# Rotating raw query chunks: the norm factor as scale and bias of the exponential

## The chip, the cores and the metric

The kernel runs on all 8 cores of one Trainium2 chip. Each core holds four of the 32 sequences (256 tokens, two tiles of 128) and does the whole computation for them; the cores exchange nothing. The metric is the device time of the slowest core in microseconds, lower is better.

## The reference, cut to what matters

Two layers, each an attention and a feed-forward, over `x` of 32 x 64 x 256. The change lies in the attention of the first layer:

```
q = rms_norm((x @ wq).reshape(B, L, 16, 128), q_norm_w)      # per head: q * rsqrt(mean(q*q) + 1e-6) * w
k = rms_norm((x @ wk).reshape(B, L, 4, 128), k_norm_w)       # k_ctx the same, from the context
q = q * cos + rotate_half(q) * sin                           # k the same; k_ctx is not rotated
scores = einsum(q, [k_ctx, k]) / sqrt(128) + causal mask on k
out = softmax(scores) @ [v_ctx, v];  x = x + out @ wo
```

The factor `rsqrt(mean(q*q) + 1e-6)` is one number per token and head. In the scores' layout a row is a token of one head, so that the factor is one number per row of a block of scores.

## The kernel before, in words

The engines TensorE (PE), VectorE (DVE), ScalarE (ACT), GpSimd (POOL) and the DMA queue on SyncE (SP) each run one queue of steps in an order that is written out by hand; a step waits on semaphores that other steps raise. Nothing reorders at run time, so what stands behind a waiting step waits too.

In the first attention the projections come in 12 chunks of 128 tokens x 512 columns (`CHUNKS`, L63): chunks 0 and 5 are context keys, 1 and 6 the sequence's own keys, and 2, 3, 4, 7, 8, 9, 10, 11 the queries of units 0 to 7 (a unit is one token tile and one group of four heads). Chunk j goes through these steps:

- `project(j)` on PE (L1310) writes bank `q_ps[j % 2]`; from chunk 2 on it waits until `chunk_norm(j - 2)` has read that bank (L1315).
- `square(j)` on ACT: four squares with row sums into `ss`.
- `mean_squares(j)` on DVE (L942, L946): mean plus epsilon, 4 columns.
- `chunk_rms(j)` on POOL (L349, L354): the power of -0.5, into `rs`.
- `chunk_norm(j)` on DVE (L966, L974): bank times `rs`, into `qn[j % 2]`.
- `rope(j)` on DVE (L977, L983 to L985; not for context keys): `qn` times cosines into `qc`, its swapped halves times sines into `qs`. There is one `qc` and one `qs`, so it waits for `rope_add` of the rotated chunk before (L982).
- `rope_add(j)` on POOL (L362): the sum, into `qr`.
- `transpose_chunk(j)` on PE, `transposed_out(j)` on ACT.

Then, per unit u: `scores0` on PE into the one bank `s_ps` (it waits for the exponential of the unit before), `max0` on DVE (L988: row maxima, and L994 times -SCALE0 as bias), `exp0` on ACT (L599, L607: four exponentials with that bias, the constant SCALE0 and a row sum), `invert0` on DVE, `normalize` on POOL (L374), `transpose_probs` on PE, `probs_out` on ACT, `attend0` on PE, `attention_high` on ACT and `attention_low` on DVE (L1020, L1024), `project_out0` on PE. Between these stand steps for weights: `query_low`, `out_low` (both L940 on DVE), `query_fold`, `segment_mask`, `value_fold`, and on POOL `factor` (L381: one of seven additions).

DVE's order around the change is at L1171 to L1230. For example `mean_squares(10)`, `rope(9)`, `out_low(4)`, `chunk_norm(10)`, `max0(3)`, `out_low(5)`, `out_low(6)`, `out_low(7)`, `invert0(3)`, `rope(10)`, `attention_low(1)`. POOL's order, from chunk 2 on, is

```
chunk_rms(2) chunk_rms(3) rope_add(2) chunk_rms(4) rope_add(3) chunk_rms(5) rope_add(4) chunk_rms(6) rope_keys2
chunk_rms(7) rope_add(6) normalize(0) chunk_rms(8) rope_add(7) normalize(1) chunk_rms(9) factor(1) rope_add(8)
normalize(2) chunk_rms(10) factor(2) factor(3) rope_add(9) normalize(3) factor(4) chunk_rms(11) factor(5)
rope_add(10) factor(6) rope_add(11) factor(7) normalize(4) ...
```

On PE, `project(6)` stands ahead of `scores0(0)`, `keys2` and `transpose_chunk(3)`. On ACT, `exp0(3)` stands ahead of `transposed_out(8)`, `value_fold(1)` and `attention_high(1)`.

Of the kernel before, what the change touches and what calls it, by code (L numbers as in the profile page):

```python
# [21 lines left out]
P = 128  # L22
D = 256
CK = D // P
SEQ = 64
# [4 lines left out]
TT = TOK // P  # L30
SPT = P // SEQ
H = 16
G = 4
HPG = H // G
HD = 128
# [30 lines left out]
ROTATED = [j for j in range(NC) if CHUNKS[j][0] != "c"]  # L66
CHUNK_OF = {t * G + g: j for j, (kind, t, g) in enumerate(CHUNKS) if kind == "q"}
# [48 lines left out]
def program(nc, dram):  # L116
    with ExitStack() as ctx:
# [114 lines left out]
        ss, ms, rs = sb("ss", [P, 2, G]), sb("ms", [P, 2, G]), sb("rs", [P, 2, G])  # L232
        keysT2 = sb("keysT2", [P, TOK])
# [95 lines left out]
        def _(pool):  # L329
# [19 lines left out]
            def chunk_rms(j):  # L349

                pool.wait_ge(s["ms_done"], j + 1)
                if j >= 2:
                    pool.wait_ge(s["qn_done"], j - 1)
                pool.tensor_tensor(rs[:, j % 2], ms[:, j % 2], minus_half[:, 0:G], ALU.pow).then_inc(s["rs_done"], 1)  # L354
# [156 lines left out]
        def _(act):  # L511
# [87 lines left out]
            def exp0(u):  # L599
                b = u % 2  # L600
                act.wait_ge(s["arg_done"], u + 1)
                if u >= 2:

                    act.wait_ge(s["t_ready"], u - 1)
                    act.wait_ge(s["inv_done"], u - 1)
                for k in range(4):
                    last = act.activation(prob[:, b, k * P:(k + 1) * P], s_ps[:, k * P:(k + 1) * P], ACT.Exp,  # L607
                                          bias=s_bias[:, b, k:k + 1], scale=SCALE0, accum_out=s_sum[:, b, k:k + 1])
                last.then_inc(s["exp_done"], 1)
# [291 lines left out]
        def _(dve):  # L901
# [40 lines left out]
            def mean_squares(j):  # L942
                dve.wait_ge(s["sq_done"], j + 1)
                if j >= 2:
                    dve.wait_ge(s["rs_done"], j - 1)
                dve.tensor_scalar(ms[:, j % 2], ss[:, j % 2], 1.0 / HD, 1e-6, ALU.mult, ALU.add).then_inc(s["ms_done"], 1)  # L946
# [19 lines left out]
            def chunk_norm(j):  # L966
                dve.wait_ge(s["rs_done"], j + 1)
                if j >= 2 and CHUNKS[j - 2][0] == "c":

                    dve.wait_ge(s["tr_ready"], j - 1)  # L970
                elif j >= 2:

                    dve.wait_ge(s["rope_done"], ROTATED.index(j - 2) + 1)
                dve.tensor_tensor(qn[:, j % 2], q_ps[j % 2].rearrange("p (g d) -> p g d", g=G), along(rs[:, j % 2], 2, HD),  # L974
                                  ALU.mult).then_inc(s["qn_done"], 1)

            def rope(j):  # L977
                n, k, half = ROTATED.index(j), 1 if CHUNKS[j][0] == "s" else 0, HD // 2
                dve.wait_ge(s["qn_done"], j + 1)
                dve.wait_ge(s["tables_done"], 2)  # L980
                if n >= 1:
                    dve.wait_ge(s["radd_done"], n)  # L982
                dve.tensor_tensor(qc[:], qn[:, j % 2], along(cos_w[:, k], 1, G), ALU.mult)  # L983
                dve.tensor_tensor(qs[:, :, 0:half], qn[:, j % 2, :, half:], along(sin_w[:, k, 0:half], 1, G), ALU.mult)
                dve.tensor_tensor(qs[:, :, half:], qn[:, j % 2, :, 0:half], along(sin_w[:, k, half:], 1, G), ALU.mult  # L985
                                  ).then_inc(s["rope_done"], 1)

            def max0(u):  # L988
                b = u % 2
                dve.wait_ge(s["s_ready"], u + 1)  # L990
                settle(dve.tensor_reduce(s_max[:, b, 0:4], s_ps[:].rearrange("p (b k) -> p b k", b=4), AX, ALU.max))
                if u >= 2:
                    dve.wait_ge(s["exp_done"], u - 1)
                dve.tensor_scalar(s_bias[:, b, 0:4], s_max[:, b, 0:4], -SCALE0, None, ALU.mult).then_inc(s["arg_done"], 1)  # L994
# [180 lines left out]
            chunk_norm(2)  # L1175
            mean_squares(3)
            rope(2)
            chunk_norm(3)
            query_low(3)
            mean_squares(4)  # L1180
            rope(3)
            chunk_norm(4)
            segment_mask()
            mean_squares(5)
            rope(4)
# [11 lines left out]
            chunk_norm(7)  # L1197
# [7 lines left out]
            chunk_norm(8)  # L1205
            mean_squares(9)
            max0(2)
            rope(8)
            query_fold(1)
            chunk_norm(9)  # L1210
# [3 lines left out]
            rope(9)  # L1214
            out_low(4)
            chunk_norm(10)
# [5 lines left out]
            rope(10)  # L1222
# [3 lines left out]
            chunk_norm(11)  # L1226
            invert0(4)
            rope(11)
# [80 lines left out]
        def _(pe):  # L1309
            def project(j):  # L1310

                kind, t, g = CHUNKS[j]
                if j >= 2:

                    pe.wait_ge(s["qn_done"], j - 1)  # L1315
# [31 lines left out]
            def transpose_chunk(j):  # L1347
                if CHUNKS[j][0] == "c":
                    pe.wait_ge(s["qn_done"], j + 1)
                    src = qn[:, j % 2]  # L1350
                else:
                    n = ROTATED.index(j)
                    pe.wait_ge(s["radd_done"], n + 1)
                    src = qr[:, n % 2]
# [153 lines left out]
            def queries2(i):  # L1508
# [4 lines left out]
                if i >= 2:  # L1513

                    pe.wait_ge(s["rope2_done"], i - 1)
                    pe.wait_ge(s["nope_done"], i - 1)
                else:
                    pe.wait_ge(s["qn_done"], NC)
# [415 lines left out]
```

## Time and profile before

| | us |
|---|---|
| median of 3 runs | 194.42 (192.69 to 194.89) |
| span of the profiled execution, slowest core (core 3) | 192.2 |
| spans of its 8 cores | 186.3 to 192.2 |
| busy: PE, DVE | 156.0 (81%), 123.0 (64%) |
| busy: ACT, POOL | 102.4 (53%), 94.2 (49%) |

The span goes from the first to the last instruction of one core; the median run is 2.2 us above it. Busy shares are means over stages with different limits, so a share of 81% is not the share of any one stage. The first attention fills about 18 to 110 us.

### The profile page before, as it was taken

How to read it: one execution, taken by the hardware profiler on the slowest of the kernel's cores; microseconds unless marked ns; L12 is line 12 of the kernel's file. 1: busy time of each engine (PE TensorE's matmuls, PEld its weight loads, DVE VectorE, ACT ScalarE, POOL GpSimd, SP SyncE). 2: the span in 40 equal slices, each digit the busy share in tenths (PEclk: the TensorE clock that was granted, in tenths of full speed). 3: DMA queues.
4: the chain of work that ended last, by engine and by line, in shares of the span. 5: the costliest groups of instructions: out<-in, count | busy, mean ns of one | idle time of the engine just before them, and what ended most of it. 6: DMA issues, size and time to landing. Idle time of an engine off the chain costs nothing. (4 is left out here: it accounts for less than half of the span.)

```text
span 192.2 us, 3356 instructions; the slowest of 8 cores (186.3 to 192.2 us)
## 1 busy us (share of the span) xinstructions
PE 156.0 (81%) x1122; PEld 120.9 (63%) x1122; DVE 123.0 (64%) x254; ACT 102.4 (53%) x308; POOL 94.2 (49%) x93
## 2 busy tenths in 40 slices
PE   0226997796896993996998997399899999999994
PEld 0112574383875872687887965187677777777793
DVE  0703689899699899664853588704865571547761
ACT  2105787997686482337869548106385425416330
POOL 1206436665768967796569798703622250022000
PEclk9999999999999997599999999759999999999999
DMA  5769999229941241343800060000000000000001
GB/s 159 99 131 345 300 320 260 82 75 352 332 173 43 70 113 47 94 189 129 349 2 3 0 218 3 0 2 0 0 3 0 3 0 0 3 2 0 3 1 54
DMA packets 10896, 19.03 MB, mean 99 GB/s; under 512 B 1200, under 2 KB 7664, under 8 KB 10496
## 3 DMA queue, kind: packets, MB, share of 16 engines
q1 hardware_dynamic: 10304, 18.39, 29.9%
q10 hardware_dynamic: 576, 0.43, 1.6%
q8 instruction: 9, 0.15, 0.3%
q14 instruction: 7, 0.06, 0.1%
HBM read 18.56 MB, written 0.26 MB: 98 GB/s over the span
## 5 line engine op out<-in xcount | busy, mean ns | idle before, releaser
L374 POOL TENSOR_TENSOR prob<-prob,s_inv 128x512 f32<-128x512 f32 x16 | 17.0, 1063 | 35.4 <-DVE s_inv L1018 29.4
L354 POOL TENSOR_TENSOR rs<-ms,minus_half 128x4 f32<-128x4 f32 x12 | 15.4, 1281 | 9.9 <-DVE ms L946 9.4
L362 POOL TENSOR_TENSOR qr<-qc,qs 128x512 f32<-128x512 f32 x10 | 13.4, 1336 | 6.0 <-DVE qs L985 6.0
L607 ACT ACTIVATE prob<-s_ps,s_bias 128x128 f32<-128x128 f32 x32 | 11.4, 373 | 6.2 <-DVE s_bias L994 6.2
L620 ACT ACTIVATE probT<-t_ps 128x512 f32<-128x512 f32 x16 | 9.5, 596 | 8.3 <-PE t_ps L1401 8.2
L571 ACT ACTIVATE sq<-q_ps 128x128 f32<-128x128 f32 x48 | 12.6, 285 | 1.0 <-PE q_ps L113 1.0
L1413 PE MATMUL o_ps<-probT,vals 128*128 128x256 f32 x32 | 9.3, 418 | 3.1 <-DVE att_lo L1024 3.1
L398 POOL TENSOR_TENSOR qf<-qc,qs 128x256 f32<-128x256 f32 x8 | 6.1, 765 | 9.8 <-DVE qs L1085 9.7
L1374 PE MATMUL n_ps<-first,xn 128*128 128x128 f32 x10 | 2.5, 343 | 10.3 <-DVE xn L924 10.3
L417 POOL TENSOR_TENSOR wg_lo<-wg_raw,wg_hi 128x512 fp32r<-128x512 f32 x8 | 10.1, 1278 | 0.5 <-ACT wg_hi L731 0.5
L571 ACT ACTIVATION_READ_ACCUMULATOR sq<-q_ps 128x1 f32 x48 | 10.4, 217 | 0.0
L974 DVE TENSOR_TENSOR qn<-q_ps,rs 128x512 f32<-128x512 f32 x12 | 8.2, 683 | 3.3 <-POOL rs L354 1.9
L111 PE MATMUL out_ps<-wo_hi,att_lo 128*128 128x256 f32 x32 | 10.1, 317 | 0.0
L1388 PE MATMUL s_ps<-keysT,qT 128*128 128x128 f32 x64 | 8.6, 277 | 1.9 <-ACT prob L607 1.9
L1401 PE MATMUL t_ps<-first,prob 128*128 128x128 f32 x64 | 9.9, 277 | 0.3
L614 ACT ACTIVATE prob<-sq 128x512 f32<-128x512 f32 x8 | 5.1, 632 | 9.4 <-DVE sq L1010 9.2
L1319 PE MATMUL q_ps<-wkc,cT 128*128 128x512 f32 x8 | 5.6, 844 | 5.4 <-DMA wkc<-in_wk_ctx 4.8
L1572 PE MATMUL out_ps<-wn,att 128*128 128x256 f32 x32 | 9.5, 449 | 0.3 <-ACT att L633 0.3
L983 DVE TENSOR_TENSOR qc<-qn,cos_w 128x512 f32<-128x512 f32 x10 | 8.5, 852 | 1.7 <-POOL qr L362 1.7
L1388 PEld LDWEIGHTS s_ps<-keysT,qT 128*128 128x128 f32 x64 | 7.9, 191 | 2.7 <-issue 2.5
L381 POOL TENSOR_TENSOR fsum<-fsum,fac 128x512 f32<-128x512 f32 x7 | 9.3, 1330 | 0.2 <-POOL fsum L381 0.2
L112 PE MATMUL out_ps<-wo_lo,att_hi 128*128 128x256 f32 x32 | 9.3, 291 | 0.0
(252 smaller groups left out, 494.7 us busy)
## 6 DMA issues: line engine op xcount, KB each, us to landing
mla_v<-in_mla_v SPq DMA_DIRECT2D x1, 2560.0 KB, 14.6
wq_raw<-in_wq SPq DMA_DIRECT2D x4, 512.0 KB, 12.1
wo_raw<-in_wo SPq DMA_DIRECT2D x4, 512.0 KB, 14.1
fac<-in_factors SPq DMA_DIRECT2D x7, 256.0 KB, 2.8
mla_q<-in_mla_q SPq DMA_DIRECT2D x1, 1280.0 KB, 7.7
mod_w<-in_mod_w SPq DMA_DIRECT2D x1, 1024.0 KB, 5.0
wg_raw<-in_w_inT SPq DMA_DIRECT2D x1, 1024.0 KB, 6.0
wg_raw<-in_w_upT SPq DMA_DIRECT2D x1, 1024.0 KB, 8.1
```

What stands on the lines that cost most here:

```text
L111: pe.matmul(out, ll, rh, start=start, stop=False, skip_group_check=True)
L112: pe.matmul(out, lh, rl, start=False, stop=False, skip_group_check=True)
L354: pool.tensor_tensor(rs[:, j % 2], ms[:, j % 2], minus_half[:, 0:G], ALU.pow).then_inc(s["rs_done"], 1)
L362: pool.tensor_tensor(qr[:, n % 2], qc[:], qs[:], ALU.add).then_inc(s["radd_done"], 1)
L374: pool.tensor_tensor(p, p, along(s_inv[:, v % 2, 0:blocks], 2, 512 // blocks), ALU.mult).then_inc(s["pn_done"], 1)
L417: pool.tensor_tensor(wg_lo[:, row, cols], wg_raw[:, row, cols], wg_hi[:, row, cols].bitcast(F32), ALU.subtract).then_inc(s["wglo_done"], 1)
L571: last = act.activation(sq[:, g], q_ps[j % 2][:, g * HD:(g + 1) * HD], ACT.Square, accum_out=ss[:, j % 2, g:g + 1])
L607: last = act.activation(prob[:, b, k * P:(k + 1) * P], s_ps[:, k * P:(k + 1) * P], ACT.Exp, bias=s_bias[:, b, k:k + 1], scale=SCALE0, accu ...
L620: act.activation(probT[:, v % 2], t_ps[:], ACT.Copy).then_inc(s["pt_done"], 1)
L1388: pe.matmul(s_ps[:, k * P:(k + 1) * P], qT[:, b, q, 2 * h:2 * h + 2].rearrange("p h t -> p (h t)"), keysT[:, SPT * t + q, g], start=k == 0 ...
L1401: last = pe.transpose(t_ps[:, k * P:(k + 1) * P], prob[:, v % 2, k * P:(k + 1) * P], ident[:])
L1572: last = pe.matmul(out_ps[:, t * D:(t + 1) * D], att[:, k], wn[:, PAIRS * half + k], start=half == 0 and k == 0, stop=half == 1 and k == P ...
```

## The change

For query chunks the norm step is left out. `rope` reads the projection's bank directly and rotates the raw query. Its factor, with 1/sqrt(128) in it, is computed as before on ACT, DVE and POOL, but goes into a table `rq` (row of the scores' layout, unit, block), which `max0` multiplies into the bias and `exp0` uses as its scale per row. To get the factor into the scores' layout, `mean_squares` of a query chunk becomes four instructions that each move 64 partitions. Key chunks keep the norm; `qn` is now counted over these (`NORMED`). A query bank is released by the squares and by the rotation (`bank_read`). DVE's order changes: `rope` stands where `chunk_norm` stood. The orders of POOL, ACT and PE are the same.

```diff
+NORMED = [j for j in range(NC) if CHUNKS[j][0] != "q"]
...
+        rq = sb("rq", [P, TT * G, G])
...
             def chunk_rms(j):
+                kind, t, g = CHUNKS[j]
                 pool.wait_ge(s["ms_done"], j + 1)
-                if j >= 2:
-                    pool.wait_ge(s["qn_done"], j - 1)
-                pool.tensor_tensor(rs[:, j % 2], ms[:, j % 2], minus_half[:, 0:G], ALU.pow).then_inc(s["rs_done"], 1)
+                if kind == "q":
+                    out = rq[:, G * t + g]
+                else:
+                    n = NORMED.index(j)
+                    out = rs[:, n % 2]
+                    if n >= 2:
+                        pool.wait_ge(s["qn_done"], n - 1)
+                pool.tensor_tensor(out, ms[:, j % 2], minus_half[:, 0:G], ALU.pow).then_inc(s["rs_done"], 1)
...
             def exp0(u):
                 act.wait_ge(s["arg_done"], u + 1)
+                act.wait_ge(s["rs_done"], CHUNK_OF[u] + 1)
...
-                                          bias=s_bias[:, b, k:k + 1], scale=SCALE0, accum_out=s_sum[:, b, k:k + 1])
+                                          bias=s_bias[:, b, k:k + 1], scale=rq[:, u, k:k + 1], accum_out=s_sum[:, b, k:k + 1])
...
             def mean_squares(j):
...
-                dve.tensor_scalar(ms[:, j % 2], ss[:, j % 2], 1.0 / HD, 1e-6, ALU.mult, ALU.add).then_inc(s["ms_done"], 1)
+                if CHUNKS[j][0] != "q":
+                    dve.tensor_scalar(ms[:, j % 2], ss[:, j % 2], 1.0 / HD, 1e-6, ALU.mult, ALU.add).then_inc(s["ms_done"], 1)
+                    return
+                for q in range(SPT):
+                    for h in range(2):
+                        last = dve.tensor_scalar(ms[h * SEQ:(h + 1) * SEQ, j % 2, 2 * q:2 * q + 2],
+                                                 ss[q * SEQ:(q + 1) * SEQ, j % 2].rearrange("p (a h) -> p h a", h=2)[:, h],
+                                                 HD * 1e-6, None, ALU.add)
+                last.then_inc(s["ms_done"], 1)
...
             def rope(j):
                 n, k, half = ROTATED.index(j), 1 if CHUNKS[j][0] == "s" else 0, HD // 2
-                dve.wait_ge(s["qn_done"], j + 1)
+                if CHUNKS[j][0] == "s":
+                    dve.wait_ge(s["qn_done"], NORMED.index(j) + 1)
+                    src = qn[:, NORMED.index(j) % 2]
+                else:
+                    dve.wait_ge(s["chunk_ready"], j + 1)
+                    src = q_ps[j % 2].rearrange("p (g d) -> p g d", g=G)
                 dve.wait_ge(s["tables_done"], 2)
                 if n >= 1:
                     dve.wait_ge(s["radd_done"], n)
-                dve.tensor_tensor(qc[:], qn[:, j % 2], along(cos_w[:, k], 1, G), ALU.mult)
+                dve.tensor_tensor(qc[:], src, along(cos_w[:, k], 1, G), ALU.mult)
...
             def max0(u):
...
-                dve.tensor_scalar(s_bias[:, b, 0:4], s_max[:, b, 0:4], -SCALE0, None, ALU.mult).then_inc(s["arg_done"], 1)
+                dve.wait_ge(s["rs_done"], CHUNK_OF[u] + 1)
+                dve.scalar_tensor_tensor(s_bias[:, b, 0:4], s_max[:, b, 0:4], -1.0, rq[:, u], ALU.mult, ALU.mult).then_inc(s["arg_done"], 1)
...
-            chunk_norm(2)
+            rope(2)
             mean_squares(3)
-            rope(2)
-            chunk_norm(3)
+            rope(3)
             query_low(3)
             mean_squares(4)
-            rope(3)
-            chunk_norm(4)
+            rope(4)
             segment_mask()
             mean_squares(5)
-            rope(4)
...
-            chunk_norm(8)
+            rope(8)
             mean_squares(9)
             max0(2)
-            rope(8)
             query_fold(1)
-            chunk_norm(9)
+            rope(9)
             invert0(2)
             attention_low(0)
             mean_squares(10)
-            rope(9)
             out_low(4)
-            chunk_norm(10)
+            rope(10)
             max0(3)
             out_low(5)
             out_low(6)
             out_low(7)
             invert0(3)
-            rope(10)
             attention_low(1)
             mean_squares(11)
             max0(4)
-            chunk_norm(11)
+            rope(11)
             invert0(4)
-            rope(11)
...
+            def bank_read(j):
+                if CHUNKS[j][0] == "q":
+                    pe.wait_ge(s["sq_done"], j + 1)
+                    pe.wait_ge(s["rope_done"], ROTATED.index(j) + 1)
+                else:
+                    pe.wait_ge(s["qn_done"], NORMED.index(j) + 1)
...
                 if j >= 2:
-                    pe.wait_ge(s["qn_done"], j - 1)
+                    bank_read(j - 2)
```

## Rows read from the trace of the kernel before

**Rows 1.** Busy by stretch: PE, PEld, DVE, ACT, POOL (instructions), clock, DMA, GB/s
```profile
60.00:70.00 10.00, 8.42 (x62) 6.64 (x61) 9.06 (x16) 5.86 (x25) 9.02 (x7) 1.00 0.27 82
70.00:80.00 10.00, 6.90 (x36) 4.15 (x35) 7.95 (x13) 4.63 (x21) 7.64 (x7) 0.74 0.23 67
```
**Rows 2.** First piece of the chain that ended last: start, length, instruction
```profile
137.50 0.20 DVE qs L1085
```
**Rows 3.** Waits, 20 to 110 us: who waited for whom, total, times, longest
```profile
POOL rs L354 <- DVE ms L946: 9.4, 7, 1.9
```
**Rows 4.** DVE's groups by form: busy us, mean ns, idle before, releasers
```profile
L983 DVE TENSOR_TENSOR qc<-qn,cos_w 128x512 f32<-128x512 f32 x10 | 8.5, 852 | 1.7 <-POOL qr L362 1.7
...
L974 DVE TENSOR_TENSOR qn<-q_ps,rs 128x512 f32<-128x512 f32 x12 | 8.2, 683 | 3.3 <-POOL rs L354 1.9 <-PE qT_ps L1360 1.3
...
L984 DVE TENSOR_TENSOR qs<-qn,sin_w 128x256 f32<-128x256 f32 x10 | 6.1, 609 | 0.0
...
L985 DVE TENSOR_TENSOR qs<-qn,sin_w 128x256 f32<-128x256 f32 x10 | 5.2, 521 | 0.0
```
**Rows 5.** DVE's timeline (start, length), chunk 2 and chunk 10
```profile
31.24 0.69 DVE L983 TENSOR_TENSOR qc<-qn,cos_w 128x512 f32<-128x512 f32 x1
31.85 0.42 DVE L984 TENSOR_TENSOR qs<-qn,sin_w 128x256 f32<-128x256 f32 x1
...
72.43 1.26 DVE L984 TENSOR_TENSOR qs<-qn,sin_w 128x256 f32<-128x256 f32 x1
73.61 1.48 DVE L985 TENSOR_TENSOR qs<-qn,sin_w 128x256 f32<-128x256 f32 x1
```
**Rows 6.** Line L946: ns min, median, max, first and last start
```profile
L946 DVE TENSOR_SCALAR ms<-ss x12: 154/168/639, 19.9 to 75.6; 128x4 f32<-128x4 f32 x12
```
**Rows 7.** DVE's timeline, two instructions into different partitions
```profile
165.92 0.21 DVE L1114 TENSOR_SCALAR modT<-mod 16x128 fp32r<-16x128 f32 x1
166.15 0.22 DVE L1115 TENSOR_SCALAR modT<-mod 16x128 fp32r<-16x128 f32 x1
```
**Rows 8.** ACT's timeline, keys out with and without a scale per row
```profile
27.66 0.71 ACT L589 ACTIVATE keysT<-qT_ps,kw_d 128x512 f32<-128x512 f32 x1
...
34.01 0.58 ACT L589 ACTIVATE keysT<-qT_ps 128x512 f32<-128x512 f32 x1
```
**Rows 9.** DVE's timeline, the norm of chunk 2
```profile
30.53 0.68 DVE L974 TENSOR_TENSOR qn<-q_ps,rs 128x512 f32<-128x512 f32 x1
```
**Rows 10.** PE's timeline, first matmuls of projects 5 and 6
```profile
33.58 1.98 PE L1319 MATMUL q_ps<-wkc,cT 128*128 128x512 f32 x4 [0.67 <-DVE qn L974]
...
38.10 0.50 PE L111 MATMUL q_ps<-wks_hi,xT_lo 128*128 128x512 f32 x1 [1.01 <-DVE qn L974]
```
**Rows 11.** POOL's timeline: `chunk_rms(9)`, `rope_add(8)`, a factor
```profile
58.03 1.01 POOL L354 TENSOR_TENSOR rs<-ms,minus_half 128x4 f32<-128x4 f32 x1
...
61.22 1.27 POOL L362 TENSOR_TENSOR qr<-qc,qs 128x512 f32<-128x512 f32 x1 [0.70 <-DVE qs L985]
...
66.28 1.26 POOL L381 TENSOR_TENSOR fsum<-fsum,fac 128x512 f32<-128x512 f32 x1
```
**Rows 12.** DVE's timeline: `max0(3)`, three `out_low`, `attention_low(1)`
```profile
66.94 0.68 DVE L991 TENSOR_REDUCE s_max<-s_ps 128x4 f32<-128x512 f32 x1
...
67.73 4.11 DVE L940 TENSOR_TENSOR wo_lo<-wo_raw,wo_hi 128x512 fp32r<-128x512 f32 x3
...
75.01 0.68 DVE L1024 TENSOR_TENSOR att_lo<-o_ps,att_hi 128x512 fp32r<-128x512 f32 x1
```
**Rows 13.** PE's timeline: `attend0(2)` and the scores of unit 5
```profile
75.84 2.05 PE L1413 MATMUL o_ps<-probT,vals 128*128 128x256 f32 x4 [3.10 <-DVE att_lo L1024]
...
82.55 1.06 PE L1388 MATMUL s_ps<-keysT,qT 128*128 128x128 f32 x8
```
**Rows 14.** Busy by stretch, columns as in rows 1
```profile
75.84:81.60 5.76, 5.76 (x21) 3.79 (x22) 3.71 (x7) 2.10 (x9) 4.69 (x4) 0.50 0.44 115
...
86.30:87.96 1.66, 0.14 (x2) 0.04 (x1) 0.12 (x1) 1.66 (x9) 1.12 (x2) 1.00 0.00 0
```

More of the change, by code:

```diff
@@ L966, in chunk_norm @@
             def chunk_norm(j):
+                n = NORMED.index(j)
                 dve.wait_ge(s["rs_done"], j + 1)
[L968 to L974, printed above, removed]
+                if n >= 2 and CHUNKS[NORMED[n - 2]][0] == "c":
+                    dve.wait_ge(s["tr_ready"], NORMED[n - 2] + 1)
+                elif n >= 2:
+                    dve.wait_ge(s["rope_done"], ROTATED.index(NORMED[n - 2]) + 1)
+                dve.tensor_tensor(qn[:, n % 2], q_ps[j % 2].rearrange("p (g d) -> p g d", g=G), along(rs[:, n % 2], 2, HD),
                                   ALU.mult).then_inc(s["qn_done"], 1)
@@ L982, in rope @@
                     dve.wait_ge(s["radd_done"], n)
-                dve.tensor_tensor(qc[:], qn[:, j % 2], along(cos_w[:, k], 1, G), ALU.mult)
-                dve.tensor_tensor(qs[:, :, 0:half], qn[:, j % 2, :, half:], along(sin_w[:, k, 0:half], 1, G), ALU.mult)
-                dve.tensor_tensor(qs[:, :, half:], qn[:, j % 2, :, 0:half], along(sin_w[:, k, half:], 1, G), ALU.mult
+                dve.tensor_tensor(qc[:], src, along(cos_w[:, k], 1, G), ALU.mult)
+                dve.tensor_tensor(qs[:, :, 0:half], src[:, :, half:], along(sin_w[:, k, 0:half], 1, G), ALU.mult)
+                dve.tensor_tensor(qs[:, :, half:], src[:, :, 0:half], along(sin_w[:, k, half:], 1, G), ALU.mult
                                   ).then_inc(s["rope_done"], 1)
@@ L1196, in _ @@
             invert0(0)
-            chunk_norm(7)
             rope(7)
@@ L1348, in transpose_chunk @@
                 if CHUNKS[j][0] == "c":
-                    pe.wait_ge(s["qn_done"], j + 1)
-                    src = qn[:, j % 2]
+                    pe.wait_ge(s["qn_done"], NORMED.index(j) + 1)
+                    src = qn[:, NORMED.index(j) % 2]
                 else:
@@ L1517, in queries2 @@
                 else:
-                    pe.wait_ge(s["qn_done"], NC)
+                    bank_read(NC - 2 + i)
                 matmul3(pe, q_ps[b], (qcT_hi[:, t], qcT_lo[:, t]), (wqa_hi[:, heads].rearrange("p h n -> p (h n)"),
```

## The prediction, before the change was run

> **What bounds the kernel now.** I read the cores first (186.3 to 192.2 us; core 3 is the profiled one and the slowest), then busy time by stretches of 10 us, then the chain that ended last, then the waits, then the timelines of DVE, POOL, PE and ACT between 18 and 100 us, where all that changes lies. In the stretches the first attention layer shows DVE and POOL both at 9 us of 10 between 60 and 70 us, and between 70 and 80 us TensorE at 6.9 with a mean clock of 0.74 [rows 1]. The chain that ended last begins only at 137.50 us [rows 2] and is nearly all TensorE; it says nothing of the stage that changes. That stage is a loop through four in-order queues, and which of them is late is read from the waits: POOL stood 9.4 us for DVE's `mean_squares` (L946) [rows 3], and TensorE, by its own timeline, 3.10 us at once for DVE's `attention_low` (L1024) [rows 13]. So before 76 us DVE is what is late, and POOL mostly waits for what DVE hands it. After about 96 us every stage hangs on the end of the first attention, so a shift there is carried to the end, one for one.
>
> **What the change takes away.** Eight `chunk_norm` (12 of L974 stay 4), 0.683 us each, some 0.60 from start to start: 4.8 us of DVE. The rotation reads PSUM in place of `qn`. In the trace the ten rotations cost 0.852, 0.609 and 0.521 us per instruction [rows 4], but undisturbed they take 0.69 and 0.42 (as in chunk 2), while the two halves of chunk 10, beside running POOL instructions, took 1.26 and 1.48 [rows 5]; the 12 reads from PSUM at L974 average 0.683 at the same width, so they show no such stretching. I take 0.69 + 0.42 + 0.42, overlapped 1.34 us from first start to last end. Against these lengths the stretching in all ten was 10 x (0.16 + 0.19 + 0.10) = 4.5 us; most of it goes.
>
> The Trainium skill (VectorE: DVE Perf Modes, section on the TRN2 errata) speaks against this edit: an instruction from PSUM has a fixed part of 120 cycles where one from SBUF has 58, some 65 ns more. By it 24 instructions would cost 1.5 us more of DVE, and the sum below would be up to that much higher. The rows above show no difference, 0.683 against 0.69, and I go by the rows.
>
> **What it adds.** (1) `mean_squares` of a query chunk becomes four instructions on 64 partitions. One of the old form takes 0.168 in the median, and 0.639 where POOL holds it up [rows 6]. The nearest row for a start partition that changes from one instruction to the next is L1114 and L1115: 0.21 long, 0.23 apart, so not overlapped [rows 7]. I take 4 x 0.175 = 0.7 us; bounds 0.3 (four at 0.07, were they overlapped) and 0.9 (four at 0.23). That is 0.6 us more per chunk, so it eats the whole 4.8 us of the norms; what DVE keeps is the stretching. (2) The exponential reads its scale per row. The nearest pair is L589, 0.71 us with a scale from `kw_d` and 0.58 without [rows 8]: 0.13 each, 4 per unit; I take 0.1, so 0.4 us per unit, bounds 0 and 0.5. ACT idles in the stage, but the exponential lies on the chain scores, maximum, exponential, next scores. (3) `max0` changes one four-column instruction for another and waits for an `rs_done` long past: nothing; it costs up to one POOL instruction (1.3 us) where POOL runs, as the old one can. `chunk_rms` waits less; its length stays 1.0 us.
>
> **What it moves, which decides.** A projection may enter its bank when `rope` of the chunk before is done, no longer when `chunk_norm` is. And `rope` waits for `rope_add` of the chunk before, because `qc` and `qs` are single. On POOL, whose order the diff leaves alone, `rope_add(2)` stands behind `chunk_rms(3)`, `rope_add(3)` behind `chunk_rms(4)`, `rope_add(8)` behind `chunk_rms(9)` and a factor, `rope_add(9)` behind `chunk_rms(10)` and two factors. Until now the norm came ahead of that wait and freed the bank; now the bank hangs on `mean_squares` 0.7, `chunk_rms` 1.0, `rope_add` 1.3, `rope` 1.34.
>
> First place, chunks 2 to 4. `chunk_norm(2)` ran at 30.53 [rows 9], right behind the weights' low halves. The longer `mean_squares(2)` ahead of these moves all by 0.55: `rope(2)` 31.1 to 32.4, `mean_squares(3)` to 33.1, `chunk_rms(3)` to 34.1, `rope_add(2)` to 35.4, `rope(3)` to 36.8. Project 5 thus starts at 36.9, not 33.58. Then `query_low(3)`, which is queued behind the waiting rotation, to 38.0, `mean_squares(4)` 38.7, `chunk_rms(4)` 39.7, `rope_add(3)` 41.0, `rope(4)` 42.3: project 6 at 42.4, not 38.10 [rows 10]. **+4.3 us**, and behind project 6 in PE's queue stand the first scores, behind its squares on ACT the values and the first exponential.
>
> Middle, 42 to 60 us. All queues run 3.5 to 4 us late; DVE gains 0.7 once (the stretched rotation of chunk 7), ACT loses 0.4 per exponential. I carry +4.
>
> Second place, chunks 9 and 10. `chunk_rms(9)` ran at 58.03, factor 1 and `rope_add(8)` after it [rows 11]; 4 us later it starts at 62.05, is done at 63.05, the factor at 64.35, `rope_add(8)` at 65.65. `rope(9)` waits for it, and behind `rope(9)` on DVE stand `invert0(2)`, `attention_low(0)` and `mean_squares(10)`: 67.0, 67.8, 68.4. Then POOL needs 1.0 + 1.3 + 1.3 + 1.3 until `rope_add(9)` is done: 73.3. The new order puts `rope(10)` ahead of `max0(3)`, which the old one did not: `rope(10)` ends at 74.6 and `max0(3)` starts then, where it started at 66.94 (+7.6). Part comes back: the three `out_low` took 4.11 us beside POOL and need 1.8 beside an idle one [rows 12]. But `attention_high(1)` is queued on ACT behind the exponential of unit 3 and two copies: 74.6, 0.9 for the maximum, 1.8 for the exponential, 1.5 for the three copies, and `attention_low(1)` starts at 78.8, not 75.01: +3.8.
>
> Third, 79 to 96 us. Before, TensorE started again at 75.84, and needed until 82.55 for the scores of unit 5 [rows 13], since after that stop of 3.10 us its clock was 0.50, which is 1.2 GHz, for 5.76 us [rows 14]; at 2.4 GHz this work is half, 2.9 us less. With the delay and a clock kept, unit 5's scores stand at 78.8 + 0.7 + 1.7 (a value fold, and scores of unit 4, now queued there) + 3.3, about 84.5: +1.9. Three exponentials at 0.4 follow on the chain of units 5 to 7: +1.2. **Sum: +3.1 us, taken as +3.0.** The profiled span is 192.2 and becomes 195.2; the median run is 194.42, 2.2 above that span, so 197.4.
>
> Bounds: with `mean_squares` at 0.3, six links are 0.4 shorter: +0.7. With 0.9 each: +1.2 more; with POOL in the way of one of its four instructions at four chunks (0.47 each), 1.9 more; with the clock falling as before, 2.9 more: +9 if all come.
>
> **Rivals.** *Clock falls (slower still).* The new stops of TensorE before projects 5 and 6 and before unit 4's scores are 2.4 to 3.2 us by the sum; the one of 3.10 in the trace was followed by 1.2 GHz. For it: the same length. Against: a shorter stop, inside 86.30 to 87.96, left the clock at 1.00 [rows 14], and much of the work behind has slack. Price 2.9: 200.3. Chance 0.12.
>
> *Swallowed (no change).* The early 4.3 us may meet slack, since DVE loses 4.5 us of stretching and PE waits anyway. It decides if attention_low(1) is at 76 or earlier: 194.4. Chance 0.24.
>
> *Faster.* One mechanism: DVE relieved before `attention_low(1)`. If `rope_add(9)` is done when DVE reaches `rope(10)`, `max0(3)` isn't held; the rotation of chunk 10 (stretched by 1.9), and one norm less make TensorE's 3.1 us gap go and with it 2.9 us of slow clock; less 1.2 for exponentials and 0.8 for longer mean squares that is -4: 190.4. For it: the wait of 3.1 is the largest of TensorE here. Against: POOL's order and the single `qc`. Chance 0.2.
>
> **Numbers.** Forecast 0.44, of which some 0.05 lie within 1%. Faster or slower by over 1% (about 1.9 us, what a measurement of this kernel tells from none): faster 0.20, within 0.28, slower 0.52. The forecast's own range is 195.5 to 199.5; with the rivals 191.5 to 200.5.
>
> **What would show it.** Four L946-like instructions per query chunk, none overlapped; rotations from PSUM all at 0.69; projects 5 and 6 starting 3 and 4 us later, released by `rope`'s last instruction; DVE's wait for POOL's `qr`, little now, at 8 us or more; `max0(3)` behind `rope(10)` near 74.6; the exponential 0.1 longer. I am wrong if DVE does not stand before the rotations, if projects 5 and 6 keep their times, or if the first attention ends no later than now.

## The result, and the profile after

The changed kernel takes 203.31 us in the median of five runs (200.6 to 212.27), the kernel before 194.42 beside it: a ratio of 1.042, with a 95% interval of 1.035 to 1.049. The ratios, here and below, leave out executions that were slower than the kernel's others (two of these five), and the profiled executions of e4 and e6 are such, so that their later steps read a little late. Slower was forecast, but 197.4, and the range ended at 200.5.

The page of the changed kernel, whose slowest core is core 3 again with a span of 198.8 us (before: 192.2): the busy line, and from the costliest groups the sum on POOL, the rotation's first product and the exponential.

```profile
PE 159.9 (80%) x1122; PEld 124.0 (62%) x1122; DVE 114.2 (57%) x270; ACT 104.8 (53%) x308; POOL 88.5 (45%) x93
...
L616 ACT ACTIVATE prob<-s_ps,s_bias,rq 128x128 f32<-128x128 f32 x32 | 14.3, 464 | 4.4 <-DVE s_bias L1019 4.4
...
L370 POOL TENSOR_TENSOR qr<-qc,qs 128x512 f32<-128x512 f32 x10 | 13.3, 1330 | 5.7 <-DVE qs L1009 5.7
...
L1007 DVE TENSOR_TENSOR qc<-q_ps,cos_w 128x512 f32<-128x512 f32 x8 | 5.4, 681 | 14.8 <-POOL qr L370 14.8
```

VectorE is busy 8.8 us less (123.0 before), as the change promises: the products average 681 ns where they averaged 852 [rows 4]. But VectorE now stands 14.8 us ahead of them for POOL's sum, where it stood 1.7 [rows 4]. The waits of 20 to 110 us say the same, and that POOL in turn waits for VectorE's means, as before [rows 3]:

```profile
DVE qc L1007 <- POOL qr L370: 14.8, 5, 4.9
POOL rq L362 <- DVE ms L961: 9.7, 7, 3.3
...
PE s_ps L1414 <- ACT qT L604: 2.7, 1, 2.7
```

To set the two kernels side by side, a step is timed from the core's first rotation, since what lies ahead of it isn't touched by the change and differs between cores: the first rotation starts between 22.65 and 28.61 us on the eight cores after, and between 23.05 and 27.55 before, as the weights arrive. On core 3 it came at 25.53 before (the first fence below) and at 28.55 after, so every time of the changed kernel's core 3 below is to be read less 3.02 beside the kernel before. VectorE's timeline of core 3 before, then after (start, length, line, what; in brackets the idle time ahead):

```profile
25.53 0.69 DVE L983 TENSOR_TENSOR qc<-qn,cos_w 128x512 f32<-128x512 f32 x1
```

```profile
28.55 0.68 DVE L1007 TENSOR_TENSOR qc<-qn,cos_w 128x512 f32<-128x512 f32 x1
...
35.47 0.68 DVE L961 TENSOR_SCALAR ms<-ss 64x2 f32<-64x2 f32 x4
38.60 0.69 DVE L1007 TENSOR_TENSOR qc<-q_ps,cos_w 128x512 f32<-128x512 f32 x1 [2.45 <-POOL qr L370]
...
44.15 0.69 DVE L1007 TENSOR_TENSOR qc<-q_ps,cos_w 128x512 f32<-128x512 f32 x1 [2.46 <-POOL qr L370]
...
70.36 1.18 DVE L961 TENSOR_SCALAR ms<-ss 64x2 f32<-64x2 f32 x4
...
77.17 0.69 DVE L1007 TENSOR_TENSOR qc<-q_ps,cos_w 128x512 f32<-128x512 f32 x1 [4.91 <-POOL qr L370]
...
78.44 0.68 DVE L1015 TENSOR_REDUCE s_max<-s_ps 128x4 f32<-128x512 f32 x1
...
82.72 0.69 DVE L1049 TENSOR_TENSOR att_lo<-o_ps,att_hi 128x512 fp32r<-128x512 f32 x1 [1.28 <-ACT att_hi L636]
```

POOL's timeline of the same core shows what the rotation of chunk 10 (77.17) waits for: the power of chunk 10, two factors and only then the sum of chunk 9.

```profile
71.62 1.52 POOL L362 TENSOR_TENSOR rq<-ms,minus_half 128x4 f32<-128x4 f32 x1 [0.64 <-DMA fac<-in_factors]
73.11 1.26 POOL L389 TENSOR_TENSOR fsum<-fsum,fac 128x512 f32<-128x512 f32 x1
74.54 1.27 POOL L389 TENSOR_TENSOR fsum<-fsum,fac 128x512 f32<-128x512 f32 x1 [0.17 <-POOL fsum L389]
75.77 1.27 POOL L370 TENSOR_TENSOR qr<-qc,qs 128x512 f32<-128x512 f32 x1
```

TensorE's timeline of that core: projects 5 and 6, which answer to [rows 10], and the scores of units 4 and 5, the last of which answers to [rows 13]. Ahead of the projects the profile names no releaser ("issue"), but they start 0.1 us after the last product of `rope(3)` (39.95) and of `rope(4)` (45.50).

```profile
40.06 3.29 PE L1345 MATMUL q_ps<-wkc,cT 128*128 128x512 f32 x4 [2.77 <-issue]
...
45.61 0.47 PE L112 MATMUL q_ps<-wks_hi,xT_lo 128*128 128x512 f32 x1 [0.77 <-issue]
...
81.76 2.08 PE L1414 MATMUL s_ps<-keysT,qT 128*128 128x128 f32 x8 [2.66 <-ACT qT L604]
...
89.89 1.06 PE L1414 MATMUL s_ps<-keysT,qT 128*128 128x128 f32 x8
```

Project 5 takes 3.29 us where it took 1.98, and the scores of unit 4 take 2.08 where those of unit 5 take 1.06. The stretches around three stops of TensorE (columns as in [rows 1]; the clock is the third figure from the end) show why: each is followed by a clock of 0.52 to 0.60.

```profile
36.89:40.06 3.17, 0.40 (x3) 0.03 (x1) 1.46 (x4) 2.33 (x10) 1.58 (x2) 1.00 0.01 3
40.06:43.28 3.22, 3.22 (x4) 0.94 (x4) 1.59 (x5) 0.00 (x0) 1.51 (x2) 0.57 0.00 0
68.07:70.50 2.43, 0.01 (x2) 0.01 (x1) 2.07 (x6) 2.00 (x8) 0.78 (x2) 1.00 0.52 119
70.50:74.32 3.82, 3.82 (x20) 3.77 (x21) 1.69 (x5) 0.00 (x0) 3.19 (x3) 0.60 0.19 61
79.11:81.76 2.65, 0.00 (x0) 0.00 (x0) 2.16 (x6) 2.41 (x10) 0.25 (x1) 0.95 0.00 0
81.76:85.00 3.24, 3.24 (x15) 2.85 (x17) 1.87 (x6) 2.02 (x11) 2.49 (x3) 0.52 0.00 0
```

### The profile page after: what moved, and what is told of

It is laid out like the page before. It is cut to its first block and busy times, and to the rows that moved or that the text cites. A ratio compares the mean times of both kernels' runs of the same rounds, so it can differ in the third digit from the quotient of the medians.

```text
span 198.8 us, 3373 instructions; the slowest of 8 cores (193.7 to 198.8 us)
## 1 busy us (share of the span) xinstructions
PE 159.9 (80%) x1122; PEld 124.0 (62%) x1122; DVE 114.2 (57%) x270; ACT 104.8 (53%) x308; POOL 88.5 (45%) x93
## 5 line engine op out<-in xcount | busy, mean ns | idle before, releaser
L616 ACT ACTIVATE prob<-s_ps,s_bias,rq 128x128 f32<-128x128 f32 x32 | 14.3, 464 | 4.4 <-DVE s_bias L1019 4.4
L362 POOL TENSOR_TENSOR rq<-ms,minus_half 128x4 f32<-128x4 f32 x8 | 9.6, 1201 | 10.4 <-DVE ms L961 9.7
L1007 DVE TENSOR_TENSOR qc<-q_ps,cos_w 128x512 f32<-128x512 f32 x8 | 5.4, 681 | 14.8 <-POOL qr L370 14.8
L1414 PE MATMUL s_ps<-keysT,qT 128*128 128x128 f32 x64 | 10.6, 318 | 4.0 <-ACT qT L604 2.7
L1414 PEld LDWEIGHTS s_ps<-keysT,qT 128*128 128x128 f32 x64 | 9.5, 226 | 5.4 <-ACT qT L604 3.1
L1345 PE MATMUL q_ps<-wkc,cT 128*128 128x512 f32 x8 | 6.9, 1016 | 6.0 <-DMA wkc<-in_wk_ctx 3.3
L1427 PEld LDWEIGHTS t_ps<-first,prob 128*128 128x128 f32 x64 | 7.7, 143 | 2.7 <-POOL prob L382 1.5
L114 PE MATMUL out_ps<-wo_hi,att_hi 128*128 128x256 f32 x32 | 9.3, 290 | 0.0
L112 PE MATMUL q_ps<-wq_hi,xT_lo 128*128 128x512 f32 x16 | 7.3, 457 | 2.3 <-DVE wq_lo L949 1.9
```

Of the source, the lines that this page charges most:

```text
L112: pe.matmul(out, ll, rh, start=start, stop=False, skip_group_check=True)
L114: return pe.matmul(out, lh, rh, start=False, stop=stop, skip_group_check=True)
L1414: pe.matmul(s_ps[:, k * P:(k + 1) * P], qT[:, b, q, 2 * h:2 * h + 2].rearrange("p h t -> p (h t)"), keysT[:, SPT * t + q, g], start=k == 0 ...
L1427: last = pe.transpose(t_ps[:, k * P:(k + 1) * P], prob[:, v % 2, k * P:(k + 1) * P], ident[:])
```

## The experiments

The table holds all of them. The first line is the kernel before: the start of a step, less the start of the first rotation on the same core, as the median of the eight cores. The other lines are differences from it in us. "Max 3" is `max0(3)`, "low 1" `attention_low(1)`, the end the last addition to the residual stream on VectorE.

| kernel | project 6 | max 3 | low 1 | max 5 | end | ratio to before (95%) |
|---|---|---|---|---|---|---|
| before, us | 11.93 | 40.76 | 48.83 | 56.42 | 161.28 | |
| the change | +5.14 | +9.16 | +5.37 | +6.07 | +6.38 | 1.042 (1.035 to 1.049) |
| e1 POOL's order | +2.62 | +2.55 | -0.58 | -0.92 | -0.56 | 1.000 (0.992 to 1.007) |
| e2 second buffers | +1.20 | +0.07 | -3.05 | -2.53 | -1.28 | 0.989 (0.976 to 1.001) |
| e3 one mean | +3.44 | +6.29 | +2.50 | +3.99 | +3.91 | 1.014 (1.006 to 1.022) |
| e4 constant scale | +5.14 | +10.47 | +6.32 | +7.24 | +6.20 | 1.029 (1.010 to 1.048) |
| e5 rotation 10 late | +5.14 | +5.54 | +3.28 | +3.07 | +3.11 | 1.016 (1.011 to 1.020) |
| e6 = e1 + e2 | +2.37 | +2.47 | -0.66 | -1.01 | +1.23 | 1.003 (0.999 to 1.007) |
| e7 = e2 + e3 | -0.64 | -3.63 | -6.33 | -6.62 | -6.22 | 0.971 (0.967 to 0.976) |
| e8 fill TensorE | +5.19 | +9.23 | +5.44 | +5.21 | +5.30 | 1.029 (1.023 to 1.035) |
| e9 rows by token | -0.46 | -3.30 | -6.25 | -6.30 | -4.91 | 0.969 (0.959 to 0.978) |

**e1, POOL's order alone.** The additions of all eight query chunks move up; the diff shows the first places and two of the later ones.

```diff
             chunk_rms(2)
-            chunk_rms(3)
             rope_add(2)
+            chunk_rms(3)
+            rope_add(3)
             chunk_rms(4)
-            rope_add(3)
...
             factor(1)
-            rope_add(8)
+            rope_add(9)
             normalize(2, 4)
             chunk_rms(10)
             factor(2)
+            rope_add(10)
             factor(3)
-            rope_add(9)
```

> POOL adds each rotation's halves directly behind the rotation, ahead of the next chunk's power and the factors; nothing else differs from the changed kernel. Times of steps are taken from the first rotation of a core and as the median of the eight cores; against the kernel before, the changed kernel has project 5 +3.5 us, project 6 +5.1, the maximum of unit 3 +9.2, the maximum of unit 5 +6.1 and the end +6.4. Theory A (the delay is a rotation that waits for the adds of the one before it, because POOL's order holds them back): project 5 comes back to +0.5 to +1.5, project 6 to +1 to +2.5, the maximum of unit 3 to +3 to +5, the end to +2 to +3.5, a ratio to the kernel before of about 1.015. Rival B (the four small instructions of the mean squares) and rival C (the scale per row in the exponential): nothing of this moves by more than 1 us and the ratio stays at about 1.04.

The first two waits of 20 to 110 us, in the answer for e1:

```profile
POOL qr L370 <- DVE qs L1009: 7.7, 5, 4.6
POOL rs L362 <- DVE ms L956: 6.6, 3, 5.5
```

The wait of 14.8 us is gone and has turned round: POOL now waits for the rotation. No instruction was added or taken away, and the end went from +6.38 to -0.56, further than I expected of it. The price of the change is this order; B and C alone would have left it.

**e2, a second pair of `qc` and `qs`.** Not shown are the waits that guard the buffer which is now used twice.

```diff
+        qcs = [(qc[:], qs[:]), (qn[:, 0], qn[:, 1])]
...
-                pool.tensor_tensor(qr[:, n % 2], qc[:], qs[:], ALU.add).then_inc(s["radd_done"], 1)
+                pool.tensor_tensor(qr[:, n % 2], *qcs[n % 2], ALU.add).then_inc(s["radd_done"], 1)
...
-                if n >= 1:
-                    dve.wait_ge(s["radd_done"], n)
+                if n >= 2:
+                    dve.wait_ge(s["radd_done"], n - 1)
+                c2, s2 = qcs[n % 2]
```

> Odd rotations write their two halves into the buffer of the normed chunks, which lies idle then, so that a rotation waits for the adds of the one before last and no longer for the last; POOL's order is that of the changed kernel. Theory A: a rotation is then free of POOL in the first place, project 5 at +0.5 to +1.5 us and project 6 at +1 to +2.5 (against +3.5 and +5.1), the maximum of unit 3 at +2 to +4 (against +9.2), the end at +2 to +3.5 and the ratio about 1.015. If the wait on the adds is not the cause but only sits where another wait would be (rivals B and C), the end stays within 1 us of the changed kernel's +6.4.

The same cause, cured on the other side of the wait, and again by more than I expected (the end at -1.28 where I had +2 to +3.5). The maximum of unit 3 is back at its old time and `attention_low(1)` 3 us ahead of it; between 66 and 95 us the clock is 1.00 on all eight cores. In VectorE's timeline of e2 another thing shows, beside POOL at work:

```profile
68.14 4.06 DVE L952 TENSOR_TENSOR wo_lo<-wo_raw,wo_hi 128x512 fp32r<-128x512 f32 x3
...
72.79 2.23 DVE L964 TENSOR_SCALAR ms<-ss 64x2 f32<-64x2 f32 x4
```

Four instructions of two columns took 2.23 us, where undisturbed four take 0.68.

**e3, the mean squares in one instruction.**

```diff
-                for q in range(SPT):
-                    for h in range(2):
-                        last = dve.tensor_scalar(ms[h * SEQ:(h + 1) * SEQ, j % 2, 2 * q:2 * q + 2],
...
+                dve.tensor_scalar(ms[:, j % 2], ss[:, j % 2], HD * 1e-6, None, ALU.add).then_inc(s["ms_done"], 1)
```

> The mean squares of a query chunk in one instruction instead of four, without moving the factors into the rows of the scores (so the factors of the output are misplaced). Rival B (four instructions in the chain square, mean, power, maximum): the end comes back by 3 us or more, ratio about 1.02. Theory A: the three instructions that go are 0.17 us each, 0.5 us a chunk, and count only where the chain passes them (chunks 2, 3 and 10): the end comes back by 0.5 to 1.5 us, project 5 and 6 by about 0.5 to 1, and the ratio stays at about 1.035.

The end came back by 2.5 us, between the two expectations, and more than A allowed. The means stand in the loop that sets the pace (power, sum, rotation), and project 6, which has the means of chunks 2 to 4 ahead of it, came back by 1.7, as if each chunk saved its 0.5 us. That this holds for every chunk up to the end is not shown.

**e4, the exponential with a constant scale**: `scale=SCALE0` in place of `scale=rq[:, u, k:k + 1]`.

> The exponential with one constant scale in place of the scale per row, so that the factor is missing from the products (the bias still holds it). Rival C (the per-row scale is on the chain of ScalarE): 0.09 us of each of 32 exponentials, up to 2.9 us, comes back at the end, ratio about 1.025. Theory A: only the units whose exponential is on the chain count, 0.36 us each from unit 3 on: the end comes back by 0.5 to 1.5 us, project 5, project 6 and the maximum of unit 0 by nothing, and the ratio stays at about 1.035.

ScalarE's group of this line, in e4 and then in the changed kernel (ns: least, median, most):

```profile
L616 ACT ACTIVATE prob<-s_ps,s_bias x32: 349/369/418, 53.6 to 103.5; 128x128 f32<-128x128 f32 x32
```

```profile
L616 ACT ACTIVATE prob<-s_ps,s_bias,rq x32: 447/458/512, 53.0 to 102.4; 128x128 f32<-128x128 f32 x32
```

The scale per row costs 0.09 us each, as priced, but the end moves by 0.2 in the median. The eight cores are no even comparison: from `attention_low(1)` to the scores of unit 5 five of them took 1.0 to 2.3 us longer here than in the changed kernel. On cores 2, 3 and 7, where that stage took the same within 0.15, `attention_low(1)` comes 0.2 to 0.4 us sooner, the maximum of unit 7 0.5 to 0.8, and the end 1.6, 0 and 0.2. So up to that maximum it is about what A allows, and C's 2.9 us shows on none of the three; what is left of it at the end stays open, and the ratio, 1.029 (1.010 to 1.048), can't tell the two apart.

**e5, the rotation of chunk 10 back behind `invert0(3)`** in VectorE's order, where it stood before.

```diff
             out_low(4)
-            rope(10)
             max0(3)
             out_low(5)
             out_low(6)
             out_low(7)
             invert0(3)
+            rope(10)
```

> The changed kernel with the rotation of chunk 10 moved back behind the reciprocal of unit 3 in VectorE's order, so that the maximum of unit 3 no longer stands behind its wait of 4.9 us for POOL. Times from the first rotation, medians of the eight cores, against the kernel before: the changed kernel has the maximum of unit 3 at +9.2 us, of unit 5 at +6.1, the end at +6.4. Theory A (the second place is this queue on VectorE): the maximum of unit 3 at +5 to +6.5, the end at +3.5 to +5. Rival D (what is lost in the second place was lost in the first already, and the rotation's wait only fills slack): the end stays at +5.5 to +6.5.

```profile
75.72 0.69 DVE L1015 TENSOR_REDUCE s_max<-s_ps 128x4 f32<-128x512 f32 x1 [0.96 <-PE s_ps L1417]
...
76.82 4.06 DVE L949 TENSOR_TENSOR wo_lo<-wo_raw,wo_hi 128x512 fp32r<-128x512 f32 x3
80.81 0.17 DVE L1026 RECIPROCAL s_inv<-s_sum 128x4 f32<-128x4 f32 x1
80.89 0.66 DVE L1007 TENSOR_TENSOR qc<-q_ps,cos_w 128x512 f32<-128x512 f32 x1
```

In VectorE's timeline of e5 the maximum now waits for TensorE, not behind a rotation, and the rotation finds its buffer free. One moved line takes 3.3 us from the end, a little more than A allowed, and it leaves the first place (project 6 at +5.14) as it was: two places, two prices.

**e6, e1 and e2 together.**

> Both cures at once, POOL's order of the first experiment and the second pair of buffers. By itself the first gave an end of -0.6 us against the kernel before, the second -1.3. Theory A: they take away the same wait, so they don't add: the end at -1 to -2.5 us, ratio 0.98 to 0.99. If they cured two different waits the end would be at -6 or less, ratio 0.965.

They don't add, but the end is at +1.2, later than with either alone; that I missed. Up to the maximum of unit 5 e6 stands where e1 does (-1.01 and -0.92), 1.5 us behind e2: with POOL's new order the second pair has no wait left to take away. Then, in POOL's timeline, `clear_b`, which stands ahead of two `normalize`, waits for a transfer:

```profile
84.06 1.04 POOL L383 TENSOR_TENSOR prob<-prob,s_inv 128x512 f32<-128x512 f32 x1
89.14 0.95 POOL L412 MEMSET wb<- 128x1024 f32 x1 [4.04 <-DMA mod_w<-in_mod_w]
...
91.22 1.04 POOL L383 TENSOR_TENSOR prob<-prob,s_inv 128x512 f32<-128x512 f32 x1
```

The probabilities of unit 5 lie behind a transfer of weights. All eight cores of e6 wait there, for 1.4 to 4.0 us; in e2 it is 0 to 2.0. That this wait is all of the loss was not tried, and the ratio, 1.003 (0.999 to 1.007), doesn't tell e6 from e1.

**e7, e2 and e3 together.**

> The second pair of buffers, and the mean squares of a query chunk in one instruction without moving the factors into the rows of the scores (the factors of the output are misplaced). One instruction in place of four took 2.5 us from the end of the changed kernel (+6.4 to +3.9), where the sum of the instructions is 0.5 us a chunk. Theory A (they weighed so much because they stood in the chain that the wait on the adds made): with the second pair the end gains only 0.5 to 1.2 us, from -1.3 to -1.8 to -2.5. Rival B (the four are dear by themselves): the end gains 2.5 us again, to -3.8.

The group of the means, in e7 and then in e2:

```profile
L962 DVE TENSOR_SCALAR ms<-ss x8: 152/287/1222, 29.5 to 71.5; 128x4 f32<-128x4 f32 x8
```

```profile
L964 DVE TENSOR_SCALAR ms<-ss x32: 147/165/1217, 28.7 to 74.9; 64x2 f32<-64x2 f32 x32
```

Rival B and beyond: one instruction for four gives 4.9 us (-1.28 to -6.22), twice what it gave with one pair of buffers. My reading is that, once the rotations don't wait for POOL, VectorE itself is late, and all eight chunks count rather than the few in the loop. VectorE spends 8.2 to 8.7 us on means in e2 by core and 4.0 to 4.8 in e7, so their own length, POOL's holds in it, would make some 4.3 us of the 4.9. Length alone is no price: in e1 the means take 13.5 to 14.0 us, 5 us more than in e2, and the end is only 0.7 later.

**e8, TensorE kept busy.**

```diff
+            def fill(out, n, w):
+                for i in range(n):
+                    pe.matmul(out, xT_hi[:, 0, 0], w, start=True, stop=True, skip_group_check=True)
...
             project(4)
+            pe.wait_ge(s["v_done"], 1)
+            fill(s_ps[:], 8, wks_hi[:, 0])
             project(5)
```

The other three calls stand ahead of `project(6)`, `project_out0(0)` and `scores0(4)`.

> The changed kernel with eight more products of 512 columns, whose results nobody reads, on TensorE in each of four stops: ahead of project 5, project 6, the first output projection and the scores of unit 4. Eight are about 1.9 us at the full clock, less than the stops of 2.1 to 2.8 us. Theory E (part of the price is the granted clock, 0.58, 0.59 and 0.52 behind the stops of core 3): the clock stays at 1.00 behind the filled stops, project 5 takes 2.0 us instead of 3.3 to 3.7, the scores of unit 4 1.06 instead of 2.08, and the end comes from +6.4 to +3.5 to +4.5. Rival F (the clock's loss lies beside VectorE's and POOL's chain): the clock comes back and the end stays at +5.5 to +6.5; longer stops would even make it later.

Project 5 and the scores of unit 4 in TensorE's timeline of e8, and two stretches of that core:

```profile
38.54 1.96 PE L1345 MATMUL q_ps<-wkc,cT 128*128 128x512 f32 x4 [0.94 <-issue]
...
80.31 1.16 PE L1418 MATMUL s_ps<-keysT,qT 128*128 128x128 f32 x8 [0.99 <-ACT qT L604]
```

```profile
28.00:48.00 20.00, 16.45 (x82) 12.19 (x81) 12.67 (x38) 13.53 (x53) 9.70 (x9) 1.00 0.30 82
66.00:95.00 29.00, 25.97 (x175) 20.70 (x176) 14.57 (x37) 16.79 (x60) 19.30 (x18) 1.00 0.35 92
```

The clock is back, and the end gains 1.1 us, just below F's range and 0.8 from E's. It is what the clock gives back less what the added products may cost, which was not taken apart. Project 6 and the maximum of unit 3 don't move at all. The changed kernel shows it by itself: on two of its cores project 5 ran at the full clock, in 1.96 us, on six in 3.29 to 3.75, and project 6 starts between 17.05 and 17.08 us after the first rotation on all eight. It waits for the rotation, whatever TensorE does.

**e9, rows by token.** The whole computation, with e2's buffers and e3's single instruction:

```diff
-                for q in range(SPT):
-                    for h in range(2):
-                        k = 2 * q + h
-                        pe.matmul(s_ps[:, k * P:(k + 1) * P], qT[:, b, q, 2 * h:2 * h + 2].rearrange("p h t -> p (h t)"),
-                                  keysT[:, SPT * t + q, g], start=k == 0, stop=False, skip_group_check=True)
+                for h in range(HPG):
+                    for q in range(SPT):
+                        pe.matmul(s_ps[q * SEQ:(q + 1) * SEQ, h * P:(h + 1) * P], qT[:, b, q, h],
+                                  keysT[:, SPT * t + q, g], start=h == 0, stop=False, skip_group_check=True)
...
-                                     probT[:, u % 2, q * 256:(q + 1) * 256], start=True, stop=True)
+                                     probT[:, u % 2].rearrange("p (h s t) -> p s h t", h=HPG, s=SPT)[:, q], start=True, stop=True)
```

> The whole computation, with the second pair of buffers, and the scores laid out so that the factors need no moving: eight products of 64 rows (one of each head and sequence) in place of four of 128, each row of the scores on the partition of its token, and the values product reading the weights in that order. The mean squares of a query chunk are then one instruction that is right where it stands. Beside the kernel before, the second pair alone gave an end of -1.3 us, and with one instruction for the mean squares, factors misplaced, -6.2. Theory B (what the four shifted instructions cost, the change gave back through them): the end at -5 to -6.5 us, ratio 0.97, if the eight products take about as long as the four. Theory A (POOL's adds are the only price; the other kernel was short because its scores were wrong): the end at -1 to -2, ratio 0.99. A third way: the products of 64 rows take twice the time of the four (about 1 us a unit more on TensorE) and the end stays at -1 to -3 with TensorE as the bound.

The scores of unit 0 in TensorE's timeline, e9 and then e2:

```profile
40.33 1.09 PE L1417 MATMUL s_ps<-keysT,qT 128*64 128x128 f32 x16
```

```profile
41.01 1.05 PE L1423 MATMUL s_ps<-keysT,qT 128*128 128x128 f32 x8
```

Twice the instructions take 1.09 us instead of 1.05. The Trainium skill (TensorE: Matmul & The Clock Gate, section on packing small matmuls) lets products that write to different partitions run at the same time, and this agrees with it. The end is at -4.9 and the ratio 0.969: this version beats both kernels, with the idea of the change in it. What a second pair of buffers would do for the kernel before was not run; there VectorE waited 1.7 us for POOL's sum [rows 4]. Against e7 it lacks 1.3 us at the end, 1.0 of it behind the maximum of unit 5; why was not looked into.

## Why the prediction was right or wrong

**Where it was right.** The mechanism is the one forecast: the bank's release moved behind a wait for POOL's sums. On core 3 (times less 3.02) the first place came out nearly to the digit: `rope(3)` at 35.58, project 5 at 37.04 (forecast 36.9), project 6 at 42.59 (42.4). The means take 0.68 to 0.75 us in six chunks (0.7), though 0.93 and 1.18 in the two others, the rotation from PSUM 0.69 and 0.41 (0.69 and 0.42), the exponential 0.09 more (0.1), and VectorE waits 14.8 us for `qr` (8 or more). The Trainium skill (VectorE: DVE Perf Modes, TRN2 errata section) gives a read from PSUM the larger fixed part; the trace does not agree here, with 681 ns from PSUM after and 0.69 us from SBUF undisturbed [rows 5], so the 1.5 us that would have followed did not come. That the stretching of the rotations went is shown too: the first products of the eight from PSUM take 0.65 to 0.69 us each, and three of them, at 57.09, 62.82 and 88.14, ran beside a POOL instruction. The Trainium skill (SBUF — State Buffer, section on the two separate sides) has VectorE and GpSimd lock one port pair for a whole instruction, VectorE where it reads two operands from SBUF or runs in a two-port mode; the rows agree, as the rotation now has one operand in SBUF and isn't held, while `out_low` with two and the small means still are (4.06 and 2.23 us in e2). That the means run in a two-port mode no run shows.

**The second place was mis-sized by 0.9.** On core 3 `max0(3)` stands at 75.42 (forecast 74.6) and `attention_low(1)` at 79.70 (78.8). Of POOL's four instructions in a row I had the power at 1.0; beside VectorE it took 1.52, and 0.17 us more went ahead of a factor. Bounding "POOL in the way" for VectorE's means alone left out that POOL is held as well.

**The step that failed is the third: "with the delay and a clock kept", unit 5's scores at 84.5, +1.9.** They stand at 86.87 on core 3, +4.3. The length that it gave the stage was right for a kept clock: from `attention_low(1)` to those scores it had 5.7 us, and three cores of the changed kernel, and all eight of e8, took 5.85 to 5.87. Two other things were wrong in it. The clock was not kept: on core 3 three stops of 2.4 to 2.8 us were each followed by 0.52 to 0.60, which is mostly 1.2 GHz; that was the rival called clock falls. Five cores so took 7.1 to 7.2 us for the stage. The stop ahead of unit 4's scores was as long on core 0, 2.74 us, and there the clock stayed up (1.16 us for the scores, 2.08 on the five). And the 2.9 us to be recovered were no property of the kernel before, but of the core that was profiled. Three of its cores (0, 3 and 4; TensorE alone), stretch 66 to 95 us:

```profile
66.00:95.00 29.00, 25.01 (x172) 0.94 0.44 152
...
66.00:95.00 29.00, 24.38 (x161) 0.88 0.43 148
...
66.00:95.00 29.00, 25.09 (x179) 1.00 0.50 153
```

Six cores had 0.94, as core 0 here, core 4 had 1.00, and only core 3 had 0.88. From `attention_low(1)` to `max0(5)` core 3 took 8.74 us, core 4 took 7.31 and the median was 7.59. The filled kernel e8, at the full clock, takes 7.36, so on a common core 0.2 us was there to win back, not 1.9. Core 3 itself does end only 3.6 us later against its own time before. That this is close to the 3.1 of the sum is luck: +4.3 stood at unit 5's scores where +1.9 was forecast, and then 0.8 came back where 1.2 was to be added. The other seven cores end 5.9 to 8.0 us later, and the slowest core, whichever it is, makes the time. I priced the change on the one core that had most to win from it. The first place has a trace of it too: project 6 stood at 12.58 from the first rotation on core 3 before, at 11.92 to 12.24 on the others, so that the +4.5 of core 3 (forecast +4.3) is +5.1 in the median.

**The last term was too large.** The 1.2 us for three exponentials did not come: from `max0(5)` to the end the medians differ by 0.3 (+6.07 to +6.38), and the constant scale of e4 gave 0.5 to 0.8 by the maximum of unit 7 on the cores that can be set beside each other. From `attention_low(1)`, then: +5.4 stands where +3.8 was forecast (0.9 of this is the second place, the rest that core 3 was 0.65 late there before), 0.7 comes on top up to `max0(5)` where 1.9 was to go, and 0.3 follows where 1.2 was to come: +6.4 against +3.1.

**The rivals.** Clock falls came true, but it costs 1.1 us (e8), not 2.9. Swallowed fell, though some slack is there: in e5, with the second place cured, the 5.1 us of project 6 are 3.3 at `attention_low(1)` and 3.1 at the end. The faster rival named its condition well, the sum of chunk 9 done when VectorE reaches the rotation of chunk 10: e2 and e1 bring that about, the clock stays at 1.00 from 66 to 95 us, and the end goes to -1.3 and -0.6, not the -4 that I gave; e7 shows what stood in between, the four means. That all bounds together give +9 stood in the text, and the range did not reach there.

**What stays open.** The ratio of 1.042 is 8.2 us of 194.4 (6.9 to 9.4 by the interval), the steps give 6.4. The rest may lie in the arrival of the weights, which sets the first rotation anywhere within 6 us, but no run here separates it. The step from the profiled span to the median run was carried over as 2.2 us and is 4.5 after (198.8 to 203.31); and of the 6.6 us by which core 3's span grew, 3.0 are its later first rotation. Neither was a term of the sum, and what sets them stays open.

## What to carry to other kernels

When a buffer's release moves to a later step, write down what that step itself waits for, in which order the other queue serves it, and what stands behind it in its own: here eight additions moved up on POOL, or a second pair of buffers, were worth 7 us, and a ratio clear of 1 came only when the split means went as well (e7, e9). A stall or a slow clock that a forecast wants to win back has to be read on all cores first, since the profiled core is the slowest and may be slow for just that. Instructions that are split to move a layout are paid in the queue that is late, once per piece and again for each hold by its neighbour; it is worth asking which other engine can produce the layout at little cost.

## What the runs showed of the hardware

- Sixteen products of 64 rows, alternating between the two halves of the partitions, took 1.09 us where eight of 128 rows took 1.05 (e9, e2).
- A TensorE at 1.2 GHz cost little here: three such stretches on core 3 after, and 1.1 us less at the end when the stops ahead of them were filled (e8). Stops of one length went both ways: 2.74 us on core 0 left the full clock, 2.66 on core 3 was followed by 0.52.
- Rotations with one operand in PSUM kept their 0.65 to 0.69 us beside a POOL instruction (three in the changed kernel); with both in SBUF their halves had taken 1.26 and 1.48 instead of 0.42 [rows 5].
- The same VectorE instruction of 64 x 2 took from 0.147 to 1.217 us in one execution (e2); the four that took 2.23 us together ran beside POOL.
- The eight cores agree within 0.05 us over the first 17 us from the first rotation to project 6 in the changed kernel, while that first rotation differs by 6 us between them.
